# Table weights by bf16 comparisons on GpSimd during the first attention, and attention outputs normalised in pairs

## The diff under test

Fewer and wider one-hots, most of them on GpSimd.

The 128 partitions now hold four copies of 32 rows, each copy tested for four values, so that four passes cover the 16 values. A task is 128 rows of weights, in four column groups of 344 or 256; a one-hot is bf16 and up to 1376 columns wide. The table is split into three bf16 parts, and every pass makes three times four matmuls with 32 output rows each. There are 14 tasks (8 of 1376 columns, 5 of 1024, 1 of 512), 56 one-hots. VectorE makes the twelve of the first three tasks in `start`, from indices that ScalarE has copied to bf16. GpSimd makes the other 44 from the int32 indices, two of them in `start` and 42 in the first attention. TensorE expands one task after each head group and the last three after the output projection, and ScalarE copies each out of PSUM. The indices of the later tasks are loaded between the weights of the following layers, and g_w and o_w are loaded after the last expansion. The scaling of o_w by the norm weight and one half of a memset move into the first delta layer. In the attention of both sequences, the outputs of the eight head groups are kept, and after the loop they are transposed and normalised two groups at a time.

```diff
+ROWS = 32
+QUADS = P // ROWS
+PASSES = LUT // QUADS
+PARTS = 3
+FH = FI // 2
+LUT_WIDTH = QUADS * FH
+INDEX_BUFFERS, HOTS = 3, 7
+LUT_START = 3
+LUT_AHEAD = 2
...
+    def load(self, sp, c):
+        task = self.tasks[c]
+        if c - INDEX_BUFFERS >= LUT_START:
+            sp.wait_ge(self.hot_ready, PASSES * (c - INDEX_BUFFERS - LUT_START + 1))
+        for q in range(QUADS):
+            for low, high, first, last, src in task["loads"]:
+                dst = self.index[c % INDEX_BUFFERS][ROWS * q + low:ROWS * q + high, first * task["width"]:last * task["width"]]
+                sp.dma_start(dst.rearrange("p (g n) -> p g n", g=last - first), src).then_inc(self.loaded[c % INDEX_BUFFERS], 16)
+    def hot_of(self, n):
+        task = self.tasks[n // PASSES]
+        return self.hot[:, n % HOTS, 0:task["groups"] * task["width"]]
+    def room(self, engine, n):
+        if n >= HOTS:
+            engine.wait_ge(self.mm, n - HOTS + 1)
+    def one_hot(self, pool, n):
+        c, v = divmod(n, PASSES)
+        task = self.tasks[c]
+        if v == 0:
+            pool.wait_ge(self.loaded[c % INDEX_BUFFERS], task["loaded"])
+        self.room(pool, n)
+        pool.tensor_scalar(self.hot_of(n), self.index[c % INDEX_BUFFERS][:, 0:task["groups"] * task["width"]],
+                           self.values[:, v:v + 1], None, ALU.is_equal).then_inc(self.hot_ready, 1)
+    def matmuls(self, pe, n, bank):
+        c, v = divmod(n, PASSES)
+        task = self.tasks[c]
+        width, hot = task["width"], self.hot_of(n)
+        for part in range(PARTS):
+            for g in range(task["groups"]):
+                mm = pe.matmul(bank[ROWS * g:ROWS * (g + 1), 0:width], self.diag[:, v, part, :],
+                               hot[:, g * width:(g + 1) * width], start=(v == 0 and part == 0),
+                               stop=(v == PASSES - 1 and part == PARTS - 1), skip_group_check=True)
+        mm.then_inc(self.mm, 1)
+    def expand(self, pe, c, bank):
+        pe.wait_ge(self.stored, c)
+        for v in range(PASSES):
+            n = PASSES * c + v
+            pe.wait_ge(self.hot_ready, n - PASSES * LUT_START + 1)
+            self.matmuls(pe, n, bank)
+    def store(self, act, c, bank):
+        task = self.tasks[c]
+        act.wait_ge(self.mm, PASSES * (c + 1))
+        act.activation(task["dst"], bank[0:task["rows"], 0:task["width"]], ACT.Copy).then_inc(self.stored, 1)
...
@@ start @@
...
+                for c in range(LUT_START):
+                    width = lut.tasks[c]["groups"] * lut.tasks[c]["width"]
+                    act.wait_ge(lut.loaded[c], lut.tasks[c]["loaded"])
                     if c >= 2:
+                        act.wait_ge(hot_ready, PASSES * (c - 1))
+                    act.activation(index_bf[:, c % 2, 0:width], lut.index[c][:, 0:width], ACT.Copy).then_inc(index_ready, 1)
+                norm_copy(act, w, banks[0], xnT_psum, xnT_ready)
+                for c in range(LUT_START):
+                    lut.store(act, c, lut_banks[c])
+                for part in range(3):
+                    split.keys(act, part)
...
-                pool.memset(C["bd"], 0.0).then_inc(zeroed, 1)
+                pool.memset(C["keys"], 0.0).then_inc(zeroed, 1)
                 pool.wait_ge(zeroed, n_zeroed)
                 norm_rstd(pool, C, w, var_ready, rstd_ready)
+                pool.wait_ge(qkv_mm, 1)
+                pool.wait_ge(values_loaded, 16)
+                for n in range(ahead, ahead + LUT_AHEAD):
+                    lut.one_hot(pool, n)
...
+                def expand(first, last):
+                    for n in range(first, last):
+                        pe.wait_ge(diag_ready, PARTS)
+                        pe.wait_ge(hot_ready, n + 1)
+                        lut.matmuls(pe, n, lut_banks[n // PASSES])
+                expand(0, 3)
+                pe.wait_ge(ident_loaded, 16)
+                norm_transpose(pe, C, w, banks[0], xn_ready, xnT_psum)
+                expand(3, 5)
                 pe.wait_ge(qkv_loaded, 16 * len(qkv_loads))
-                norm_transpose(pe, C, w, banks[0], xn_ready, xnT_psum)
-                expand(LUT_FIRST)
                 project_qkv(pe, C, w["xnT"], banks, xnT_ready, qkv_mm)
-                for c in range(LUT_FIRST + 1, len(chunks)):
-                    expand(c)
-                add_parts(len(chunks) - 1)
+                expand(5, ahead)
...
+                def one_hots(first, last):
+                    for n in range(first, last):
+                        c, v = divmod(n, PASSES)
+                        dve.wait_ge(index_ready, c + 1)
+                        lut.room(dve, n)
+                        hot = lut.hot_of(n)
+                        dve.tensor_scalar(hot, index_bf[:, c % 2, 0:hot.shape[1]], lut.values[:, v:v + 1], None,
+                                          ALU.is_equal).then_inc(hot_ready, 1)
...
-                for c in range(LUT_FIRST + 2, len(chunks)):
-                    one_hots(c)
...
@@ attention_layer @@
...
+            for dst, src in C["loads"]["experts"]:
+                sp.dma_start(dst, src).then_inc(arrived["experts"][0], 16)
+            lut.load(sp, 2 * LUT_START)
+            for dst, src in C["loads"]["delta"]:
+                sp.dma_start(dst, src).then_inc(arrived["delta"][0], 16)
+            for c in range(2 * LUT_START + 1, len(lut.tasks)):
+                lut.load(sp, c)
+            sp.wait_ge(lut.mm, PASSES * len(lut.tasks))
+            for dst, src in C["loads"]["late"]:
+                sp.dma_start(dst, src).then_inc(arrived["late"][0], 16)
+        @block.gpsimd
+        def _(pool):
+            for n in range(PASSES * LUT_START + LUT_AHEAD, PASSES * len(lut.tasks)):
+                lut.one_hot(pool, n)
...
+        def transpose_out(pair):
+            pe.wait_ge(outT_ready, 2 * pair + 2)
             pe.wait_ge(masked, 2 * GROUPS * units)
             for t in range(NT):
-                mm = pe.transpose(banks[k][:, t * P:(t + 1) * P], heads_out[:, t, k * P:(k + 1) * P], C["ident"])
+                for i in range(2):
+                    at = (2 * t + i) * P
+                    mm = pe.transpose(out_bank[pair][:, at:at + P], outT[:, 2 * pair + i, t * P:(t + 1) * P], C["ident"])
+            mm.then_inc(out_mm, 1)
...
-        for u in range(units + 3):
-            if u >= 3:
-                transpose_out(u - 3)
-            if 1 <= u <= units:
+        for u in range(units):
+            if u:
                 transpose_probs(u - 1)
             if u + 1 < units:
                 score(u + 1, 0)
-            if 2 <= u < units + 2:
+            if u >= 2:
                 weigh_values(u - 2)
             if u + 1 < units:
                 score(u + 1, 1)
-            if u == units + 1:
-                transpose_heads(0)
+            if lut:
+                if u == 0:
+                    pe.wait_ge(keys_dve, 2)
+                    pe.wait_ge(keys_act, 2)
+                lut.expand(pe, LUT_START + u, banks[7])
+        transpose_probs(units - 1)
+        weigh_values(units - 2)
+        for pair in range(units // 2 - 1):
+            transpose_out(pair)
+        weigh_values(units - 1)
+        transpose_heads(0)
+        transpose_out(units // 2 - 1)
         project_heads(0)
         transpose_heads(1)
         project_heads(1)
+        if lut:
+            for c in range(LUT_START + units, len(lut.tasks)):
+                lut.expand(pe, c, banks[7])
...
+            if lut and 1 <= u <= units:
+                lut.store(act, LUT_START + u - 1, banks[7])
             if u >= 2:
                 act.wait_ge(pv_mm, u - 1)
-                if u >= 3:
-                    act.wait_ge(out_mm, u - 2)
-                act.activation(outT, banks[6][:, 0:SEQ], ACT.Copy).then_inc(outT_ready, 1)
+                act.activation(outT[:, u - 2, :], banks[6][:, 0:SEQ], ACT.Copy).then_inc(outT_ready, 1)
         for k in range(KD):
             act.wait_ge(headsT_mm, k + 1)
-            act.activation(headsT[:, k, :], banks[k][:, 0:SEQ], ACT.Copy).then_inc(headsT_ready, 1)
+            act.activation(headsT[:, k, :], head_bank[k][:, 0:SEQ], ACT.Copy).then_inc(headsT_ready, 1)
+        if lut:
+            for c in range(LUT_START + units, len(lut.tasks)):
+                lut.store(act, c, banks[7])
...
-        def normalise(u):
-            dve.wait_ge(out_mm, u + 1)
-            part = banks[7][:, 0:SEQ].rearrange("p (t j d) -> p t j d", t=NT, j=GROUPS)
+        def normalise(pair):
+            dve.wait_ge(out_mm, pair + 1)
+            part = out_bank[pair].rearrange("p (t h d) -> p t h d", t=NT, h=2 * GROUPS)
+            if pair:
+                dve.wait_ge(out_done, pair)
             dve.reciprocal(inv_sum, part[:, :, :, HD]).then_inc(recip_done, 1)
-            dve.wait_ge(recip_done, u + 1)
-            dst = heads_out.rearrange("p t (g j d) -> p t g j d", g=NKV, j=GROUPS)
-            dve.tensor_tensor(dst[:, :, u], part[:, :, :, 0:HD], spread(inv_sum, 3, HD),
```

(140 more changed lines are left out.)

127 lines of the change are left out of this document (30 added, 97 removed).

## The computation

```python
# attention: 32 query heads and 8 key heads of width 8, hidden size 256, 256 tokens
attn = softmax(where(causal, -inf, q @ k.T * SCALE))
x = x + (attn @ v) @ wo.T
x = x + experts(layernorm(x))          # 8 experts, top 2, and a shared one
x = x + delta_attention(layernorm(x))  # 16 heads of 128, o_w of 256 x 2048
# the last feed-forward: every weight is lut[idx], idx in 0..15
gate = h @ lut[gate_idx].T             # gate_idx, up_idx: 688 x 256, int32
up = h @ lut[up_idx].T
x = x + (silu(gate) * up) @ lut[down_idx].T   # down_idx: 256 x 688
```

## The kernel as it stood

| | before |
|---|---|
| time, median of 2 runs | 640.5 us (639.49 to 641.5) |
| the profiled execution | 639.17 us, slowest core's span 637.4 us |
| spans of the eight cores | 629.8 to 637.4 us |
| TensorE busy | 495.6 us (78%) |
| VectorE busy | 449.3 us (70%) |
| ScalarE busy | 333.8 us (52%) |
| GpSimd busy | 139.9 us (22%) |
| one-hots on VectorE (L298) | 98, 45.0 us |
| matmuls that expand the table (L270) | 154 in the trace, 36.5 us |

### One profiled run, no edit

How to read it: one execution, slowest core, us unless ns; L and a number is a source line. 1 busy time by engine, 2 the same in 40 slices (tenths; PEclk the granted TensorE clock), 3 DMA queues, 4 the chain that set the end, 5 groups by cost and what they waited for, 6 DMA issues and landing times. The chain is left out here.

```text
span 637.4 us, 10616 instructions; the slowest of 8 cores (629.8 to 637.4 us)
## 1 busy us (share of the span) xinstructions
PE 495.6 (78%) x3467; PEld 367.1 (58%) x3475; DVE 449.3 (70%) x1454; ACT 333.8 (52%) x898; POOL 139.9 (22%) x142
## 2 busy tenths in 40 slices
PE   2887567596974789898885776968599899888677
PEld 2674445396751466575564555956474666656455
DVE  4998588486678867786767866858686686867311
ACT  2578688562770424656447864536503455565310
POOL 4000000272130024343300005702100233343100
PEclk9999689877897879999998996879978799999968
DMA  6232298200010200000000000000103000000000
GB/s 143 63 82 55 62 319 260 62 1 2 5 34 9 66 1 3 0 19 2 1 0 2 1 2 1 1 2 7 39 1 83 2 2 1 2 2 1 1 1 16
DMA packets 26230, 21.57 MB, mean 34 GB/s; under 512 B 17056, under 2 KB 23872, under 8 KB 25408
## 3 DMA queue, kind: packets, MB, share of 16 engines
q1 hardware_dynamic: 24800, 20.09, 11.3%
q10 hardware_dynamic: 1376, 0.80, 0.6%
HBM read 18.99 MB, written 1.90 MB: 33 GB/s over the span
## 5 line engine op out<-in xcount | busy, mean ns | idle before, releaser
L298 DVE TENSOR_SCALAR one_hot<-index,lut_values 128x688 fp32r<-128x688 int32 (+2 forms) x98 | 45.0, 524 | 12.0 <-DMA lut_values<-in_lut_values 8.2
L363 POOL TENSOR_TENSOR work<-work,neg_half 128x2 f32<-128x2 f32 x8 | 5.9, 741 | 194.9 <-DVE work L357 194.9
L270 PE MATMUL bank<-one_hot,lut_diag 128*128 128x344 f32 (+2 forms) x154 | 36.5, 375 | 14.1 <-DVE lut_diag L304 11.3
L679 ACT ACTIVATE work<-work 128x128 f32<-128x128 f32 (+1 forms) x128 | 47.1, 444 | 0.0
L1358 PE MATMUL bank<-g_w,work 128*128 128x512 f32 x56 | 30.9, 692 | 13.9 <-DVE work L1875 13.0
L730 DVE CUSTOM_DVE_ANT_0 work<-psum_scores,causal 128x128 f32<-128x128 f32 (+1 forms) x128 | 37.8, 352 | 2.4 <-PE psum_scores L570 2.3
L270 PEld LDWEIGHTS bank<-one_hot,lut_diag 128*128 128x128 f32 x154 | 28.2, 214 | 18.9 <-issue 11.3
L1875 DVE TENSOR_TENSOR work<-work 128x110 f32<-128x110 f32 (+20 forms) x236 | 38.5, 240 | 0.1
L1475 PE MATMUL bank<-o_w,work 128*128 128x256 f32 x128 | 34.3, 416 | 4.4 <-ACT work L1672 2.3
L1206 POOL TENSOR_TENSOR work<-work 128x512 f32<-128x512 f32 x16 | 21.5, 1342 | 67.1 <-ACT work L1594 67.0
L1246 POOL TENSOR_TENSOR work<-work,neg_half 128x4 f32<-128x4 f32 x16 | 16.5, 1032 | 87.4 <-DVE work L1957 87.4
(11 more groups left out here) (257 smaller groups left out, 1316.2 us busy)
## 6 DMA issues: line engine op xcount, KB each, us to landing
qkv_w<-in_qkv_wT SPq DMA_DIRECT2D x1, 3072.0 KB, 23.8
gate_up<-in_gate_up SPq DMA_DIRECT2D x1, 2304.0 KB, 11.4
g_w<-in_g_wT SPq DMA_DIRECT2D x1, 2048.0 KB, 24.3
o_w<-in_o_wT SPq DMA_DIRECT2D x1, 2048.0 KB, 13.8
index<-in_gate_idxT SPq DMA_DIRECT2D x8, 172.0 KB, 5.8
index<-in_up_idxT SPq DMA_DIRECT2D x8, 172.0 KB, 3.0
index<-in_down_idxT SPq DMA_DIRECT2D x20, 64.0 KB, 2.2
down<-in_down SPq DMA_DIRECT2D x1, 1152.0 KB, 15.7
```

Of the source, the lines that this page charges most:

```text
L270: mm = pe.matmul(lut_bank(c, m)[:, 0:b - a], diag[:, v, :, :].rearrange("p s n -> p (s n)"), hot[:, a:b], start=(v == 0), stop=(v == PAIRS ...
L298: dve.tensor_scalar(one_hot[:, n % ONE_HOTS, 0:width], index[:, c % INDEX_BUFFERS, 0:width], values[:, v:v + 1], None, ALU.is_equal).then_ ...
L679: act.activation(cols, cols, ACT.Exp, bias=neg_max[u % 2][:, n:n + 1], scale=-1.0).then_inc(exp_done, 1)
```

## Measured

New time over old: 1.0707, so slower.

| | before | after |
|---|---|---|
| median | 641.37 us (638.77 to 644.87, 10 runs) | 687.01 us (684.75 to 701.62, 11 runs) |
| ratio, after to before | | 1.0707, 95% interval 1.0679 to 1.0735 |
| slowest core of the profiled execution | 637.4 us | 685.5 us |

The change makes the kernel 7% slower, 46 us. Medians and their ranges are over all executions, while a ratio and its interval, and the time of the kernel with quarter-width one-hots (one execution of six), use only those in which neither die of the chip ran longer at a lower clock than the other.

A forecast was written before the change was run, and what follows sets the result against it. The prediction took VectorE to bound the kernel where the change acts. Its terms, 37 - 19 - 4 + 3 - 1 = 16 us gained, gave 624 us, between 606 and 644 us, with chances 0.56 faster, 0.30 the same, 0.14 slower.

The forecast's parts named there:

- What bounded the kernel: Where the change acts, VectorE was taken as the bound, making 37 more one-hots from 28.5 us until 65.5 us.
- the gain ahead of the attention: Before the first attention: split near 28 us, attention near 37 us instead of 73.75 us, about 37 us gained.
- the rate of GpSimd's comparison: In the first attention: estimated 1.3 ns a column, 1.8 us a one-hot, 7 us a task of four one-hots.
- The three tasks behind the output projection: After the first attention's output projection: these expansion tasks delay the experts by some 4 us.
- The bound: GpSimd's comparison rate: between a memset's 0.85 ns a column and a two-input operation's 2.1 ns (1.06 us for 512).
- the worst case: GpSimd compares at 2.1 ns a column: 42 one-hots take 100 us, experts wait until about 140 us, time about 656 us.
- The price of the expansion in TensorE's queue: Between first-attention head groups: a task takes 3 us of TensorE; eight groups grow from 4.3 to about 6.7 us, 19 us lost.
- The pairwise normalisation: Second sequence's attention: 0.42 us of VectorE saved per head group, 3 us in all, the epilogue about as long.
- The added work of the delta layer: In the delta layer: the later o_w scaling and the added memset cost about 1 us.

## Looking back

### Why the prediction was wrong

- **What bounded the kernel: right; the gain ahead of the attention: nearly right, with a cost left out.** Before, VectorE made 37 more one-hots between the rotary step and the split of queries and keys. With them gone the first transpose of the attention came at 38.6 us instead of 73.8 us: 35.2 us gained, where 37 us were forecast. The forecast had nothing for GpSimd's first two comparisons in this stretch, and they held up VectorE: two additions took 3.66 us instead of 0.88 us, and a scaling 3.67 us instead of 0.22 us. With GpSimd comparing only a quarter of the columns these took 1.03 and 0.46 us, and the first transpose came 4 to 6 us earlier on the same cores, so the number came close in part by luck.
- **The failed step, and the main cause: the rate of GpSimd's comparison.** The prediction set it at 1.3 ns a column, between a memset (0.85 ns) and an operation with two inputs (2.1 ns). It measured 2.73 ns: 3.76 us for 1376 columns. The 42 one-hots of the attention and behind it ran without a gap from 38.6 to 168.5 us, 130 us, and TensorE, which must expand a task before it may transpose the next head group's probabilities, took up their pace: 15.0 us a group, four comparisons of 1376 columns (11.3 us with 1024 columns), where 4.3 us stood before and 6.7 us were forecast. The three tasks behind the output projection were to delay the experts by 4 us; this stretch grew by 15.7 us, as the experts' transposes stand behind the expansion in TensorE's queue, and their normalisation waited 15.3 us for a short GpSimd operation queued behind the last comparison. From the first transpose to the experts the kernel needed 131.2 us instead of 51.0 us, 80 us lost where 23 us were forecast. With GpSimd comparing only a quarter of the columns, and all else as it was, a group took 6.0 us and the kernel 622.4 us (one execution); with VectorE making the same one-hots (0.93 us for 1376 columns) it took 635.6 us instead of 687.0 us, 0.993 times the kernel before instead of 1.071 times.
- **The bound was the fault, more than the point within it.** A two-input operation on GpSimd, 1.06 us for 512 columns, was taken as the most that a one-input comparison could cost, and the worst case, 656 us, came from it. It was also among the cheapest of its kind: the same trace of the kernel before has two-input operations of 512 columns at 1.34 us, 2.6 ns a column, and by these the 47,000 columns would have been estimated at 124 us, near the 130 us measured. That the comparison costs as much was still for a measurement to show. Three types read, a multiplication instead of the comparison and a constant instead of the scalar from a tile left it at 3.68 to 3.76 us, and f32 written instead of bf16 at 1.56 us for 512 columns; a plain cast of 1024 columns took 1.04 us beside 2.84 us. The range ended at 644 us, below even the 656 us of the worst case.
- **The Trainium skill** says in GPSIMD Engine Reference, section 8 (Key points), that VectorE is about twice as fast in elementwise work. The measurement decides otherwise for this instruction: 3.76 us beside 0.93 us is a factor of 4.0.
- **The price of the expansion in TensorE's queue: priced too high for the matmuls, and hidden.** A task was taken as 3 us of TensorE between two groups, and a group, with GpSimd's 7 us a task, as 6.7 us against 4.3 us. With a quarter of the columns compared, a task's 48 matmuls took 1.93 us and a group 6.0 us (6.65 us on the slowest core). There the stretch from the first transpose to the residual addition took 20 us longer than before, close to the 19 us forecast, but 6.3 us of this were a wait for indices still to be loaded, which the forecast did not have. In the changed kernel nothing of this decides, as the queue waits for GpSimd.
- **The pairwise normalisation: right in kind, a little less.** The second attention took 43.5 us instead of 45.9 us, 2.3 us where 3 us were forecast. With the pairs alone on the kernel before, the traces of one core show 2.2 us in the second attention and 2.5 us in the first; the timing, 0.9973 with an interval of 0.9916 to 1.003, does not separate it from zero.
- **The added work of the delta layer: mis-sized, with another mechanism.** About 1 us was forecast, and 3.2 us were measured, all ahead of the layer's first transpose. The memset of 4096 columns on GpSimd started 0.08 us before VectorE's two normalising operations, and these took 3.89 us instead of 0.73 us. With the memset put behind them they took 0.73 us. The scaling of o_w inside the layer cost nothing that shows: from its first transpose to the second attention 181.0 us beside 180.5 us. The Trainium skill, SBUF — State Buffer, section "Who interferes with whom", says that a VectorE operation which uses both port pairs and a GpSimd instruction block each other wholly, and that whoever comes first keeps the ports. The trace agrees, as far as the times go: the first of the two took 3.57 us, until the memset was through.

### What to carry to other kernels

Work moved to an idle engine has to be priced by a row of that same instruction on that engine; the nearest other instruction is no bound, one of the cheapest such rows least of all, and where no row exists the range must be wide, or one operation be measured first. When the moved work is consumed from inside another engine's queue, the slow engine's time for one item becomes the pace of everything behind it, however idle the others are: here four comparisons set each head group. An engine takes its work in order, so ask also what short operation will stand behind the moved work: here the experts' normalisation waited 15.3 us. And work placed "where GpSimd is free" is not free beside VectorE's additions and scalings within SBUF: a memset cost VectorE 3.2 us here, two comparisons 6 us.

### What the runs showed of the hardware that was not expected

- On GpSimd a tensor-scalar operation took 0.60 us for 128 columns, 1.56 us for 512, 2.84 us for 1024 and 3.76 us for 1376, about 2.5 ns for each further column. At 512 columns that is more than the two-input operations (1.04 to 1.34 us). Its time didn't depend on the type read: 3.755 us from bf16, 3.755 us from f32, 3.763 us from int32. A cast of 1024 columns took 1.04 us.
- GpSimd's comparisons took the same time beside whatever VectorE did, and it was VectorE that was held up: the first two took 7.54 us together, the later ones 3.76 us each, and beside the first two VectorE's additions and scaling with all operands in SBUF took 3.66 and 3.67 us instead of 0.88 and 0.22 us. In the attention VectorE was not held up where it reads PSUM: its copies of 512 columns out of PSUM took 0.69 us in both kernels.
- The matmuls with 32 output rows, whose four column groups write to different parts of a bank, go forty-eight in 1.93 us, or 0.04 us each for 344 columns. The whole expansion took 36.6 us of TensorE's busy time for the 648 matmuls in the trace, beside 43 us for the 176 of the kernel before.
- TensorE's granted clock was 0.76 on average between 38 and 151 us, while it waited for GpSimd after each short burst, beside 0.91 between 73 and 121 us before. Twelve transposes took 2.82 us instead of the 1.47 us of the kernel before, the lower of the two levels (1.2 and 2.4 GHz) instead of the higher. As GpSimd ran without a gap from 38.6 to 168.5 us, this cost nothing by itself.
